# The last group's layer c by four heads and by graph, with weight splits moved in the first turns

### What does this kernel compute?

```python
x = layernorm(x + L0(x, adj, adj, b))                 # max over the neighbours, relu
x = layernorm(x + ((adj @ x) @ weight + bias))        # L1
x = layernorm(x + L2(x, w_qkv, w_proj, ..., adj))     # L2: layer "a", masked attention, 8 heads, inner norm
x = layernorm(x + L3(x, adj, Wq, bq, Wk, bk, Wv, bv, Wo, bo))   # L3: layer "c"

def L3(x, adj, ...):                                  # x is 128 graphs x 128 nodes x 256, float32
    q, k, v = (x @ Wq + bq, x @ Wk + bk, x @ Wv + bv)             # 8 heads of 32
    scores = einsum('bqhd,bkhd->bhqk', q, k) / sqrt(32)
    scores = scores + (1.0 - adj)[None, None, :, :] * -1e9
    attn = softmax(scores, axis=-1)
    out = einsum('bhqk,bkhd->bqhd', attn, v).reshape(b, n, d)
    return out @ Wo + bo
```

### Which lines change?

In the last group of layer c, exponentials, reciprocals and normalisation go by four heads, with the last four of the second graph normalised on VectorE. The order of the turns changes; two of the four transposed blocks are drained by VectorE, as is the upper half of the group before it. The second graph's values and projection use two more PSUM banks, and upper half, lower half, projection, residual, statistics, power, output and store go by graph. Apart from that, the splits of the weights and the constants of the first turns move from the start or end of a turn to its middle, some into the turn before.

```diff
-    "v_a": 0, "pv_c": 1, "pv_a": 0,
+    "v_a": 0, "pv_c": 1, "pv_a": 0, "pv_f": 3, "proj_f": 4,
...
+                if num == GROUPS - 1:
+                    for u in range(PAIR):
+                        sp.wait_ge(out_made, 2 * g + u + 1)
+                        sp.dma_start(out_v[g][:, u, :], out_sb[:, num % 2, u, :]).then_inc(stored[num % 2], 16)
+                    return
...
+            def last_turn(u, b, g, num):
+                pe.wait_ge(half_normed, 2 * u + b + 1)
+                wait_bank(pe, f"T_c{u}{b}", g, num)
+                for n in range(4):
+                    last = pe.transpose(PT[b][:, n, :], of(E["c"], num)[:, u, 4 * b + n, :], ident[:, :])
+                last.then_inc(pT_done["c"][b], 1)
+            def last_values(u, b, g, num):
+                use = "pv_f" if u else "pv_c"
+                if b == 0:
+                    wait_bank(pe, use, g, num)
+                    pe.wait_ge(drained["v_c"], g + 1)
+                pe.wait_ge(pT_copied["c"][b], 2 * g + u + 1)
+                at = (u * DC + b) * N
+                for n in range(4):
+                    h = 4 * b + n
+                    last = pe.matmul(bank(use)[32 * n:32 * n + 32, at:at + N],
+                                     of(v["c"], num)[:, u, h * HD:(h + 1) * HD],
+                                     pT["c"][u][b][:, n, :], start=True, stop=True)
+                if b == PAIR - 1:
+                    last.then_inc(graph_pv, 1)
+            def last_project_out(u, g, num):
+                use = "proj_f" if u else "proj_c"
+                wait_bank(pe, use, g, num)
+                pe.wait_ge(graph_upper, u + 1)
+                for part, (x, s) in enumerate(((0, 0), (0, 1), (1, 0))):
+                    if part == 2:
+                        pe.wait_ge(graph_lower, u + 1)
+                    for c in range(DC):
+                        last = pe.matmul(bank(use)[:, 0:D], oT["c"][x][:, u, c, :], wo_sb["c"][s][:, c, :],
+                                         start=(part == 0 and c == 0), stop=(part == 2 and c == DC - 1))
+                last.then_inc(graph_proj, 1)
...
             def body(at):
-                rep = at(0)[1]
-                if rep == 2:
-                    bias_through_projection()
                 turn("c", 0, 0, *at(6))
                 turn("c", 0, 1, *at(6))
                 queries("c", *at(5))
                 project_v("a", *at(3))
                 l0_product(*at(0))
+                if at(2)[1] == 0:
+                    bias_through_projection()
                 transpose_input("a", *at(2))
...
-                turn("c", 0, 1, *last(1))
-                turn("c", 0, 0, *last(1))
+                last_turn(0, 0, *last(1))
+                last_turn(0, 1, *last(1))
                 project_out("c", *last(2))
-                turn("c", 1, 0, *last(1))
-                turn("c", 1, 1, *last(1))
-                values("c", 0, 0, *last(1))
-                values("c", 0, 1, *last(1))
-                values("c", 1, 0, *last(1))
-                values("c", 1, 1, *last(1))
-                project_out("c", *last(1))
+                last_values(0, 0, *last(1))
+                last_values(0, 1, *last(1))
+                last_turn(1, 0, *last(1))
+                last_turn(1, 1, *last(1))
+                last_project_out(0, *last(1))
+                last_values(1, 0, *last(1))
+                last_values(1, 1, *last(1))
+                last_project_out(1, *last(1))
...
+            def last_exps(u, part, g, num):
+                if part == 0:
+                    act.wait_ge(masked["c"], 2 * g + u + 1)
+                    for b in range(PAIR):
+                        act.wait_ge(pT_done["c"][b], 2 * (g - len(E["c"])) + u + 1)
+                    act.wait_ge(inverted["c"], 2 * (g - 1) + u + 1)
+                for h in range(part * UNIT_HEADS // 2, (part + 1) * UNIT_HEADS // 2):
+                    last = act.activation(of(E["c"], num)[:, u, h, :], of(nt["c"], num)[:, u, h, :], ACT.Exp,
+                                          scale=-1.0, bias=of(nmax["c"], num)[:, u, h:h + 1],
+                                          accum_out=esum["c"][:, u, h:h + 1])
+                last.then_inc(half_exped, 1)
...
+            def last_upper(u, g, num):
+                act.wait_ge(graph_pv, u + 1)
+                act.copy(oT["c"][0][:, u, :, :],
+                         bank("pv_f" if u else "pv_c")[:, u * D:(u + 1) * D]).then_inc(graph_upper, 1)
...
-                rep = at(0)[1]
-                if rep == 1:
-                    split_weights(1, 2)
-                if rep == 2:
-                    split_weights(2, 5)
-                if rep == 3:
-                    split_weights(5, N_WEIGHTS)
                 drain_pT("c", 0, 1, *at(6))
                 exps("a", 0, 0, *at(3))
                 drain_q("c", *at(5))
...
                 upper_half("pv_c", *at(6))
                 exps("c", 0, 1, *at(5))
                 l0_out(*at(0))
+                if at(0)[1] == 0:
+                    split_weights(1, 2)
+                if at(0)[1] == 1:
+                    split_weights(2, 5)
+                if at(0)[1] == 2:
+                    split_weights(5, N_WEIGHTS)
...
-                exps("c", 0, 0, *last(1))
-                exps("c", 0, 1, *last(1))
-                upper_half("pv_c", *last(2))
-                exps("c", 1, 0, *last(1))
-                exps("c", 1, 1, *last(1))
+                last_exps(0, 0, *last(1))
+                last_exps(0, 1, *last(1))
                 drain_v("c", *last(1))
-                drain_pT("c", 0, 0, *last(1))
-                drain_pT("c", 0, 1, *last(1))
+                last_exps(1, 0, *last(1))
+                last_exps(1, 1, *last(1))
+                last_upper(0, *last(1))
                 drain_pT("c", 1, 0, *last(1))
                 drain_pT("c", 1, 1, *last(1))
-                upper_half("pv_c", *last(1))
+                last_upper(1, *last(1))
...
+            def vector_drain_pT(u, b, g, num):
+                dve.wait_ge(pT_done["c"][b], 2 * g + u + 1)
+                dve.tensor_copy(pT["c"][u][b][:, :, :], PT[b][:, :, :]).then_inc(pT_copied["c"][b], 1)
+            def vector_upper(use, g, num):
+                dve.wait_ge(done[use], g + 1)
+                dve.tensor_copy(SPLIT[use][0][0][:, :, :, :], bank(use)[:, :]).then_inc(upper_made[use], 1)
+            def last_invert(u, part, g, num):
+                dve.wait_ge(half_exped, 2 * u + part + 1)
+                dve.wait_ge(normed["c"], 2 * (g - 1) + u + 1)
+                heads = slice(4 * part, 4 * part + 4)
+                dve.reciprocal(rinv["c"][:, u, heads], esum["c"][:, u, heads]).then_inc(half_inverted, 1)
+            def last_normalise(u, part, g, num):
+                dve.wait_ge(half_inverted, 2 * u + part + 1)
+                dve.wait_ge(half_normed, 2 * u + part)
+                heads = slice(4 * part, 4 * part + 4)
+                dve.tensor_tensor(of(E["c"], num)[:, u, heads, :], of(E["c"], num)[:, u, heads, :],
+                                  rinv["c"][:, u, heads].unsqueeze(2).to_broadcast([P, 4, N]),
+                                  ALU.mult).then_inc(half_normed, 1)
...
+            def last_lower(u, g, num):
+                dve.wait_ge(graph_upper, u + 1)
+                dve.tensor_tensor(oT["c"][1][:, u, :, :], bank("pv_f" if u else "pv_c")[:, u * D:(u + 1) * D],
+                                  oT["c"][0][:, u, :, :].bitcast(F32), ALU.subtract).then_inc(graph_lower, 1)
...
+            def last_residual(u, g, num):
+                dve.wait_ge(graph_proj, u + 1)
+                dve.wait_ge(x3b_made, g + 1)
+                dve.wait_ge(out_made, 2 * g)
+                dve.tensor_tensor(h3[:, u, :], bank("proj_f" if u else "proj_c")[:, 0:D], x3b[:, num % 2, u, :],
+                                  ALU.add).then_inc(graph_sum, 1)
+            def last_statistics(u, g, num):
+                dve.wait_ge(graph_sum, u + 1)
+                dve.bn_stats(st["nc"][:, u, :], h3[:, u, :]).then_inc(stats_made["nc"], 1)
+                dve.wait_ge(stats_made["nc"], 2 * g + u + 1)
+                dve.memset(gate[:, :], 0.0)
+                dve.bn_aggr(mv["nc"][:, u, :], st["nc"][:, u, :]).then_inc(aggr_made["nc"], 1)
...
+            def last_out(u, g, num):
+                p = num % 2
+                dve.wait_ge(graph_rstd, u + 1)
+                dve.wait_ge(stored[p], (g - p) * 8)
+                dve.tensor_scalar(out_sb[:, p, u, :], h3[:, u, :], mv["nc"][:, u, 0:1], rstd["nc"][:, u:u + 1],
+                                  ALU.subtract, ALU.mult).then_inc(out_made, 1)
...
             def body(at):
-                rep = at(0)[1]
                 lower_half("yT", *at(1))
                 mask("a", 1, *at(3))
                 l2_scale(*at(4))
...
                 l0_statistics(*at(0))
                 invert("a", 0, *at(3))
                 l0_max(*at(0))
+                if at(0)[1] == 0:
+                    split_weights(0, 1)
```

(74 more changed lines are left out.)

### Where does the old version spend its time?

The page is one execution under the profiler, slowest core; times in us unless marked ns, Lnnn a source line. Parts: engine busy times, 40 slices in busy tenths (PEclk is TensorE's granted clock), DMA queues, the critical chain, the costliest instruction groups (busy, mean ns, idle before and its releaser), DMA issues.

```text
span 1581.4 us, 57526 instructions
## 1 busy us (share of the span) xinstructions
PE 1533.2 (97%) x18309; PEld 1420.1 (90%) x18309; DVE 1450.3 (92%) x7634; ACT 1439.9 (91%) x5448; POOL 1116.4 (71%) x1350
## 2 busy tenths in 40 slices
PE   6799999999999999999999999999999999999996
PEld 4689999999999999999999999999999999999976
DVE  6599999999999999999999999999999999999886
ACT  4589999999999999999999999999999999999995
POOL 3477777777777777777777777777777777777754
PEclk9899999999999999999999999999999999999998
DMA  3000100000000000000000000000000000000000
GB/s 112 15 9 22 29 16 27 27 13 27 27 13 27 27 13 27 27 13 27 27 13 27 27 13 27 27 13 27 27 13 27 27 13 27 27 13 20 15 15 28
DMA packets 38645, 37.31 MB, mean 24 GB/s; under 512 B 3264, under 2 KB 38336, under 8 KB 38592
## 3 DMA queue, kind: packets, MB, share of 16 engines
q1 hardware_dynamic: 38592, 36.65, 7.6%
HBM read 19.86 MB, written 16.78 MB: 23 GB/s over the span
## 4 chain that ended last, share of the span: by engine, by line
POOL 49%; issue 37%; PE 6%; DVE 5%; POOLq 1%; ACT 1%; DMA 0%; DVEq 0%; SPq 0%; ACTq 0%
POOL E_a_sb L1309 8%; POOL E_c_sb L1309 7%; POOL rstd_n L1325 5%; POOL x3b L1314 5%; POOL ox L1385 4%; POOL x2b L1314 4%; POOL x1b L1314 4%; POOL rstd_nc L1325 3%; POOL rstd_no L1325 3%; PE S L412 2%; POOL ve_n L1321 1%; PE GB L426 1%; DVE nt_a_sb L1007 1%; PE PT L466 1%; POOL sh L1338 1%
## 5 line engine op out<-in xcount | busy, mean ns | idle before, releaser
L1309 POOL TENSOR_TENSOR E_c_sb<-E_c_sb,rinv_c 128x1024 f32<-128x1024 f32 x128 | 243.1, 1899 | 249.8 <-DVE rinv_c L1017 249.8
L745 ACT ACTIVATE E_a_sb<-nt_a_sb,nmax_a 128x128 f32<-128x128 f32 x1024 | 399.3, 407 | 2.4 <-DVE nmax_a L1007 2.3
L745 ACT ACTIVATE E_c_sb<-nt_c_sb,nmax_c 128x128 f32<-128x128 f32 x1024 | 400.2, 404 | 1.0 <-DVE nmax_c L1007 1.0
L1309 POOL TENSOR_TENSOR E_a_sb<-E_a_sb,rinv_a 128x1024 f32<-128x1024 f32 x128 | 243.1, 1900 | 124.1 <-DVE rinv_a L1017 124.1
L1007 DVE CUSTOM_DVE_ANT_0 nt_a_sb<-S,bias_a 128x128 f32<-128x128 f32 x1024 | 225.9, 287 | 1.9 <-issue 1.9
L1007 DVE CUSTOM_DVE_ANT_0 nt_c_sb<-S,bias_c 128x128 f32<-128x128 f32 x1024 | 221.9, 286 | 2.1 <-issue 2.1
L745 ACT ACTIVATION_READ_ACCUMULATOR E_a_sb<-nt_a_sb,nmax_a 128x1 f32 x1024 | 209.3, 204 | 0.0
L745 ACT ACTIVATION_READ_ACCUMULATOR E_c_sb<-nt_c_sb,nmax_c 128x1 f32 x1024 | 205.5, 201 | 0.0
L756 ACT COPY pT_sba<-PT 128x512 f32<-128x512 f32 x256 | 138.0, 593 | 32.9 <-PE PT L466 32.9
L466 PE MATMUL PT<-ident,E_a_sb 128*128 128x128 f32 x1024 | 136.5, 276 | 6.2 <-POOL E_a_sb L1309 6.2
L756 ACT COPY pT_sb<-PT 128x512 f32<-128x512 f32 x256 | 137.4, 594 | 4.2 <-PE PT L466 4.2
(11 more groups left out here) (148 smaller groups left out, 5081.0 us busy)
## 6 DMA issues: line engine op xcount, KB each, us to landing
x<-in_x_dram SPq DMA_DIRECT2D x64, 256.0 KB, 2.7
out_dram<-out_sb SPq DMA_DIRECT2D x64, 256.0 KB, 2.2
whole_wqkv<-in_L_gnn_w_qkv_dram SPq DMA_DIRECT2D x1, 768.0 KB, 7.7
whole_w<-in_L_gnn_weight_dram SPq DMA_DIRECT2D x1, 256.0 KB, 3.1
whole_wp<-in_L_gnn_w_proj_dram SPq DMA_DIRECT2D x1, 256.0 KB, 6.3
whole_wo<-in_L_gnn_Wo_dram SPq DMA_DIRECT2D x1, 256.0 KB, 6.6
whole_wq<-in_L_gnn_Wq_dram SPq DMA_DIRECT2D x1, 256.0 KB, 6.9
whole_wk<-in_L_gnn_Wk_dram SPq DMA_DIRECT2D x1, 256.0 KB, 6.6
```

The costliest lines, as they stand in the source:

```text
L745: last = act.activation(of(E[L], num)[:, u, h, :], of(nt[L], num)[:, u, h, :], ACT.Exp, scale=-1.0, bias=of(nmax[L], num)[:, u, h:h + 1], ...
L1309: pool.tensor_tensor(of(E[L], num)[:, u, :, :], of(E[L], num)[:, u, :, :], rinv[L][:, u, :].unsqueeze(2).to_broadcast([P, UNIT_HEADS, N]), ...
```

### How fast was the old version?

| | |
|---|---|
| time, median of 3 runs | 1581.91 us (1579.46 to 1582.76) |
| the profiled execution's own time | 1583.22 us |
| its span | 1581.4 us |
| PE busy | 1533.2 us (97%) |
| DVE busy | 1450.3 us (92%) |
| ACT busy | 1439.9 us (91%) |
| POOL busy | 1116.4 us (71%) |

### Did it help?

Change in run time: -0.68%.

The changed kernel takes 1569.67 us (median of 5, 1569.21 to 1574.60) against 1581.91 us before (median of 5, 1579.46 to 1583.26). The ratio is 0.9932, with a 95% interval of 0.9922 to 0.9943: about 10.8 us less, 12.2 us by the medians. 1578.8 us was forecast, with a range down to 1576.2 us.

The account below looks back on a forecast made before the run. The prediction saw the end act first: one group left, waiting in series, TensorE idle for GpSimd, then at clock 0.50. Sum: 1581.9 - 2.1 (end) - 1.0 (first turns) = 1578.8 us, range 1576.2 to 1582.0.

Parts of the forecast that it names:

- the first turns give 1.0 us net: Start of the kernel: moved weight splits start the values product 1 to 1.7 us earlier, less a late upper half; 1.0 us.
- The cost that never came: First turns: the first upper half of yT comes about 1 us later, behind the wide cast.
- the mechanism: Last group: four heads a piece on GpSimd let first transposes start 1.9 us earlier, leaving a gap of about 1.3 us.
- The sum: Forecast total, 1581.9 - 2.1 - 1.0 = 1578.8 us; for the end it took 2.1 us.
- the upper bound: End of the kernel: with the full clock, the last output ends up to 3.8 us earlier.
- the lower one: End of the kernel: with old durations and the slow clock, the last output ends 1.3 us earlier.
- The rival that was feared: Last stage: VectorE's queue becomes the chain, early wide cast costs 1 us; about 1583.0 us, no chance of its own given.
- both terms: The gains forecast for the end, 2.1 us, and for the first turns, 1.0 us net.

### Why was the prediction wrong: the first turns gave seven times their term?

**Outright.** The kernel became 0.68% faster, and the larger part stands in the first turns, not in the last stage: with the moved splits and constants alone it took 7.1 us less (4.6 to 9.8), with the new end alone 4.4 us less (2.7 to 6.2). The prediction had 1.0 and 2.1 us. The cause in the first turns is double: VectorE comes sooner to what TensorE waits for, and TensorE's clock falls less often for it.

**The step that failed: "the first turns give 1.0 us net".** It was counted from one wait of one turn, 1 to 1.7 us less before the first values product (layer a's values, before which TensorE stood still in the fourth and again in the fifth turn), and 1 us back for a late upper half. The product started 2.1 us earlier, at 34.01 instead of 36.14 us, and the next turn's 4.8 us earlier, at 55.12 instead of 59.92 us. Three things were missed.

- *Two engines in each other's way.* The constants and the last split were taken at the same price wherever they stand. Before, they ran while GpSimd was adding 128x512 elements, and took 1.52, 1.31 and 1.75 us; at their new places no such addition runs, and they take 0.45, 0.22 and 0.68 us: 3.2 us of VectorE gone. With the order of before and only GpSimd's first addition held back, the constants took 0.47 and 0.22 us and the kernel was 1.9 us faster (0.5 to 3.5). The Trainium skill, "SBUF — State Buffer", in "Who interferes with whom", says that a VectorE instruction in a two-port mode contends with GpSimd, as does one with two inputs in SBUF when GpSimd reads SBUF, and that the later one waits for the whole instruction. The trace agrees both ways: `bias_a`, one of the constants, ended with GpSimd's addition, and in the run with GpSimd held back it was GpSimd that took 2.77 instead of 1.27 us beside a split.
- *The low clock that follows idle time.* Before, TensorE stood still for 3.6 and 3.7 us in the fourth and fifth turn, waiting for VectorE, which was splitting weights ahead of what TensorE needed. The granted clock then fell from 1.00 to 0.50 (1.2 instead of 2.4 GHz), and the next 5 us of matmuls ran at half rate. With the splits moved, the idle times are 1.65 and 1.41 us. When the old order was kept and only the gaps were filled with transposes that nobody reads, the kernel became 4.9 us faster (3.2 to 6.6). That shows the clock as a cause by itself. The Trainium skill, "TensorE: Matmul & The Clock Gate", in "What's actually happening", says that a gate passes a part of the clock's pulses by how busy TensorE has been lately, half of them when it has been idle; the trace agrees (0.50 after 3.59 us of idle time).
- *The cost that never came.* The wide cast was said to delay the first upper half of yT (the transposed product of adj and x in layer 1) by 1 us. It ran at 10.47 us in time in which ScalarE was idle, and the upper half began at 11.91 us in both kernels.

**How the two causes share the gain, as far as traces tell.** In the profiled execution of the whole change about 17 us of the first 90 ran at half rate, as many as before, and yet the ninth turn came 4.4 us earlier: that part is order and undisturbed VectorE, not the clock. In the profiled execution with the splits and constants moved alone only 3.4 us ran at half rate, and the ninth turn came another 5.7 us earlier. Filling the gaps also left 3.4 us at half rate, and there the ninth turn came 4.2 us earlier with the order of before. These are single executions, but they give either cause 4 to 6 us.

**The end: the mechanism was right, the size half of what came.** Normalising four heads at a time on GpSimd brought the first transposes forward and cut TensorE's wait for them from 3.26 to 1.28 us, where about 1.3 us was forecast. The sum took 2.1 us, between 1.3 (slow clock) and 3.8 (full clock). The new end alone measured 4.4 us, and its profiled execution held the full clock as long as TensorE worked on the end: there the end took 18.1 us instead of the 22.0 us of the profile before, 3.9 us less. In the profiled execution of the whole change the clock did fall, and the end gave 2.5 us. So by the traces the upper bound was about right and the lower one too low. No row of the profile before shows whether the clock would hold in the new end.

**The rival that was feared**, VectorE's queue as the new chain with a time of 1583.0 us, did not come. VectorE does hold the last steps in series, but the output's last wait shrank to 0.71 us.

**The range** ended at 1576.2 us, about what both terms give at their best (3.8 and 1.7 us). It had the full clock at the end but nothing for the clock in the first turns. The mean granted clock shows what was missing: 0.991 to 0.993 in every recorded execution before, 0.995 or 0.996 in four of the five after, and those four are 4.0 to 5.4 us shorter than the fifth, at 0.992.

**What stays open.** How the median 7.1 us divide: the first constants moved alone gave 3.5 us, the later splits 5.7 us, the filled gaps 4.9 us, with intervals too wide to add them up, and what the moved casts on ScalarE and the moved product on TensorE do by themselves was not tried. Why the same order keeps the clock in one execution and loses it in another was not tried either, nor which part of the new end carries its gain. And 1.7 us of the profiled pair lie in the loop, whose code is the same: two runs with the old end also took 1402.6 us there, and one with the constants moved took 1404.2 us like the kernel before, so this seems to lie between executions and not in the change.

### What carries over to other kernels?

In the first turns of a pipeline, look at what stands ahead of the step that TensorE waits for: work that is needed later belongs into the next idle time of its engine. Price a TensorE wait by what the clock does after it as well, reading the granted clock of the next window: here some 7 us of useless transposes, put into idle time, gave 4.9 us. Compare an instruction's duration with the same instruction elsewhere in the trace: one that takes two to six times as long beside a large GpSimd instruction is a hint that it only has to be moved.

### What did the runs show of the hardware?

- Work that nobody reads can make a kernel faster: 60 transposes added, 4.9 us less.
- VectorE and GpSimd hindered each other in both directions. The instruction that started later was the one that grew: a 0.22 us `tensor_scalar` to 1.31 us, a 1.27 us addition to 2.77 us. Beside a GpSimd instruction of 128x2 elements, 0.69 us long, the same `tensor_scalar` kept its 0.22 us.
- The clock also fell without one long wait. In the new end the idle times of TensorE before the fall were 1.28 and 0.43 us, and it stood at 0.50 from 1558.8 to 1560.8 us; the same order in another execution kept 1.00.
